# A fused convolution and attention chain: taps of the depthwise convolution, table loads, rounding and the second replication are placed anew

**Trace summary.** One profiled execution on the slowest core, in us unless ns is written; L12 is line 12 of the kernel. 1 busy time (PEld: TensorE's weight loads), 2 busy tenths in 40 slices (PEclk: granted clock), 3 DMA queues, 4 the chain that ended last, 5 costly groups with the idle time before them and its releaser, 6 DMA issues.

```text
span 357.2 us, 6436 instructions
## 1 busy us (share of the span) xinstructions
PE 319.0 (89%) x2428; PEld 216.6 (61%) x2428; DVE 231.5 (65%) x401; ACT 166.1 (47%) x332; POOL 139.2 (39%) x178
## 2 busy tenths in 40 slices
PE   7999588988989989888888879989989999999886
PEld 7477344334344443434334338778989999889876
DVE  3589477878778797887865663435756314364586
ACT  2353755756677575756667530014022302484410
POOL 3507567887648385584878832000000000000000
PEclk9999679999999999999999999999999998999999
DMA  5530200000100003940000004000000000000000
GB/s 177 199 51 0 88 32 1 32 29 2 52 2 29 32 0 86 135 55 0 3 1 2 0 2 168 2 0 1 2 0 4 2 0 2 1 2 0 2 1 29
DMA packets 23712, 10.93 MB, mean 31 GB/s; under 512 B 20930, under 2 KB 21954, under 8 KB 23426
## 3 DMA queue, kind: packets, MB, share of 16 engines
q1 hardware_dynamic: 23681, 10.53, 11.4%
HBM read 8.03 MB, written 2.49 MB: 29 GB/s over the span
## 4 chain that ended last, share of the span: by engine, by line
PE 58%; DVE 22%; ACT 9%; issue 7%; POOL 2%; DMA 1%; DVEq 0%; SPq 0%; ACTq 0%
PE PS L1226 10%; PE PS L1238 8%; PE PS L1451 8%; DVE prod L676 7%; PE PS L1210 4%; PE PS L1137 4%; PE PS L1311 3%; ACT rows L990 2%; PE PS L1159 2%; PE PS L1303 2%; PE PS L1254 2%; DVE mhat L669 2%; PE PS L1513 2%; PE PS L1550 2%; PE PS L1396 1%
## 5 line engine op out<-in xcount | busy, mean ns | idle before, releaser
L676 DVE SCALAR_TENSOR_TENSOR prod<-tent_x,PS 128x1024 f32<-128x1024 f32 (+1 forms) x80 | 87.7, 1105 | 4.0 <-PE PS L1226 3.3
L1003 ACT ACTIVATE tent_x<-PS 128x512 f32<-128x512 f32 (+1 forms) x80 | 44.3, 554 | 44.1 <-PE PS L1212 43.8
L487 POOL TENSOR_SCALAR tent_x<-tent_x 128x512 f32<-128x512 f32 (+1 forms) x80 | 45.8, 581 | 39.4 <-ACT tent_x L1003 37.7
L1226 PE MATMUL PS<-mhat_hi,img_hi 64*128 64x512 f32 (+1 forms) x160 | 40.2, 497 | 13.2 <-DVE prod L676 13.0
L491 POOL TENSOR_TENSOR mhat_lo<-mhat,mhat_hi 128x512 fp32r<-128x512 f32 (+1 forms) x40 | 47.9, 1198 | 4.9 <-ACT mhat_hi L1010 2.6
L1137 PE MATMUL PS<-idle 128*128 128x128 f32 x370 | 48.5, 287 | 1.0 <-POOL idle L458 1.0
L1137 PEld LDWEIGHTS PS<-idle 128*128 128x128 f32 x370 | 46.4, 202 | 3.3 <-issue 2.1
L669 DVE SCALAR_TENSOR_TENSOR mhat<-PS,above 128x512 f32<-128x512 f32 (+1 forms) x40 | 25.4, 635 | 27.8 <-PE PS L1212 27.1
L1238 PE MATMUL PS<-prod,deform 128*32 128x512 f32 (+1 forms) x320 | 39.2, 562 | 0.0
L1210 PE MATMUL PS<-rows,tables 56*128 56x512 bf16 (+1 forms) x80 | 30.2, 378 | 8.6 <-ACT rows L990 3.6
L1210 PEld LDWEIGHTS PS<-rows,tables 56*128 56x128 bf16 x80 | 7.5, 94 | 46.2 <-issue 26.1
(11 more groups left out here) (299 smaller groups left out, 543.9 us busy)
## 6 DMA issues: line engine op xcount, KB each, us to landing
taps<-taps_dram SPq DMA_DIRECT2D x16, 120.0 KB, 3.9
cblock<-cblock_dram SPq DMA_DIRECT2D x1, 1585.5 KB, 6.8
mix<-mix_dram SPq DMA_DIRECT2D x1, 1462.0 KB, 6.2
taps_dram<-taps_half SPq DMA_DIRECT2D x4, 256.0 KB, 2.1
taps_dram<-taps_half SPq DMA_DIRECT2D x4, 224.0 KB, 2.3
deform<-deform_dram SPq DMA_DIRECT2D x1, 788.5 KB, 7.2
img<-m_plus_dram SPq DMA_DIRECT2D x1, 512.0 KB
img<-m_minus_dram SPq DMA_DIRECT2D x1, 512.0 KB
```

Source lines behind the costliest of these rows:

```text
L487: nc.gpsimd.tensor_scalar(tent, tent, -1.0, 1.0, ALU.mult, ALU.add).then_inc(tent_ready, 1)
L676: V.scalar_tensor_tensor(prod[:, q % 2, 2 * k:2 * k + 2, 0:w], tent_x[:, q % NBUF, :, 0:w], 0.0, PS[:, SUM + 2 * k:SUM + 2 * k + 2, 0:w], ...
L1003: A.activation(tent_x[:, q % NBUF, half, 0:w], PS[:, REP_X, 0:w], ACT.Abs).then_inc(dist_x_ready, 1)
L1226: last = M.matmul(PS[:, SUM + 2 * k + half, 0:w], image[g, b, k, :], points[g, q % NBUF, 0:w], start=(i == 0), stop=(i == 2))
```

**Old kernel.**

| what | value |
| --- | --- |
| time, median of 3 runs | 357.53 us (357.4 to 358.34) |
| the profiled execution | 359.37 us, its span on the core 357.2 us |
| TensorE matmul busy | 319.0 us, 89% of the span |
| VectorE busy | 231.5 us, 65% |
| ScalarE busy | 166.1 us, 47% |
| GpSimd busy | 139.2 us, 39% |
| granted TensorE clock, mean | 0.981 |
| granted clock, 40 to 50 us | 0.58 |
| chain that ended last | PE 58%, DVE 22%, ACT 9%, issue 7% |

**Task.**

```python
def _gn(v, G=32, eps=1e-05):                      # mean and variance of each channel over the image
    ...
def _forward(x, w_in, b_in, dw_w, dw_b, ln_g, ln_b, w_off, b_off, w_msk, b_msk, w_out, b_out):
    x_proj = x @ w_in + b_in
    x1 = conv_general_dilated(x, dw_w, (1, 1), [(1, 1)] * 2, feature_group_count=C) + dw_b   # depthwise 3x3
    mu = jnp.mean(x1, -1, keepdims=True)
    var = jnp.mean((x1 - mu) ** 2, -1, keepdims=True)
    x1 = (x1 - mu) * jax.lax.rsqrt(var + EPS) * ln_g + ln_b
    x1 = jax.nn.gelu(x1, approximate=False)
    offset = x1 @ w_off + b_off
    mask = jax.nn.softmax((x1 @ w_msk + b_msk).reshape(n, H, W, G, P), axis=-1)
    ...
    sampled = _grid_sample_nhwc(img, grids)       # bilinear, at 9 shifted points a pixel and group
    out = (sampled * m[..., None]).sum(2)
    return out @ w_out + b_out
...
x = x + _L0_conv_ref(_gn(x), ...)
x = _L1_conv_ref(x, ...)
t = t + _L2_attn_ref(_ln_t(t), ...)
t = t + _L2_ffn_ref(_ln_t(t), ...)                # its filters: softmax weights, sigma and phi
t = t + _L3_attn_ref(_ln_t(t), ...)
t = t + _L3_ffn_ref(_ln_t(t), ...)
```

**Modification.**

- Depthwise convolution: four taps stay matmuls (9 before); VectorE computes the other five in one tensor_scalar and four scalar_tensor_tensor passes over rows of both images together, and one matmul with the centring matrix adds them.
- The small steps on bn, w_phi and the softmax weights are placed elsewhere in VectorE's program, and so are the loads of phi.
- ScalarE clears the gaps of the point parts at the start (GpSimd did), and dummy operations on ScalarE load the tables for sqrt, gelu and exp ahead of their use.
- GpSimd's rounding remainders of images 1 to 7 are spread: 1 to 3 before the loop and 4 to 7 in chunks 1 to 4.
- In the loop two bf16 casts a unit go from VectorE to ScalarE, one chunk later; the filter pieces are computed in other chunks.
- The second replication of a chunk stands ahead of the column sum of the chunk before, not behind it.
- Dummy matmuls: 9 for 7, 6 for 14 and 1 more in the prelude, 7 for 20 before the loop.

```diff
@@ -184,6 +184,20 @@
         bias_raw = spare[:, BQ * NP * QG:]
         dw_taps = prod[:].rearrange("p a c w -> p (a c w)")[:, 0:NP * P].rearrange("p (a b) -> p a b", a=NP)
         dw_bias = sb("dw_bias", [P, 1], until=layer0)
+        PE_TAPS = 4
+
+        def tap_input(p):
+            i, j = divmod(p, 3)
+            return xn_pad[:, :, i:i + H, j:j + W]
+
+        DW_ROWS = 2 * HP - 2
+        dw_part = ln_all[:, 2:4].rearrange("p a n -> p (a n)")[:, 0:DW_ROWS * W].rearrange("p (y x) -> p y x", x=W)
+        dw_part_2 = ln_all[:, 2:4].rearrange("p a n -> p (a n)")[:, 0:2 * HP * W].rearrange("p (b n) -> p b n", b=B2)[:, :, 0:T]
+
+        def tap_rows(p):
+            i, j = divmod(p, 3)
+            return xn_pad[:].rearrange("p b y x -> p (b y) x")[:, i:i + DW_ROWS, j:j + W]
+
@@ -306,8 +320,10 @@
             sem("dw_taps_ready"), sem("dw_bias_ps"), sem("dw_bias_ready"), sem("centre_ps"), sem("centred"), sem("squared"), sem("var_ps"))
         std_ready, rstd_ready, rstd_ps, normed, gelu_ready = (
             sem("std_ready"), sem("rstd_ready"), sem("rstd_ps"), sem("normed"), sem("gelu_ready"))
+        dw_part_ready = sem("dw_part_ready")
         mxy_ps, mxy_ready, logit_ready, exp_ready = (
             sem("mxy_ps"), sem("mxy_ready"), sem("logit_ready"), sem("exp_ready"))
+        weighted_ready = sem("weighted_ready")
         first_parts, high_parts, rest_ready, mid_parts, low_parts = (
             sem("first_parts"), sem("high_parts"), sem("rest_ready"), sem("mid_parts"), sem("low_parts"))
@@ -368,14 +384,16 @@
         TURN_AT = 2
-        TAPS_AT = {b * NCH + k: (j,) for j, (b, k) in enumerate((b, k) for b in range(1, 5) for k in range(TURN_AT))}
+        TAPS_AT = {b * NCH + k: (j,) for j, (b, k) in
+                   enumerate((b, k) for b in range(1, 6) for k in range(TURN_AT) if 1 <= NCH * (b - 1) + k <= 20 and (b, k) != (5, 1))}
+        IMAGE_AT = {1: 4, 2: 5, 3: 6, 4: 7}
         LOGIT_AT = {NCH * (u - 2) + 1: u for u in range(2, B)}
         EXP_AT = {q + 1: u for q, u in LOGIT_AT.items()}
         HIGH_AT = {0: 1, **{q + 2: u for q, u in LOGIT_AT.items()}}
         MID_AT = {q + 1: u for q, u in HIGH_AT.items()}
-        MIX_AT = (4, 7, 8, 9)
+        MIX_AT = (7, 8, 9, 10)
         TAPS_SPLIT_AT = tuple(range(30, 38))
         TAPS_PIECE = sum(SEGS) // 16 * 4 * C // len(TAPS_SPLIT_AT)
@@ -405,15 +423,6 @@
                 sp.dma_start(w_out[i * C:i * C + 8, :], src).then_inc(w_out_loaded, 16)
             sp.dma_start(cblock[:], cblock_in).then_inc(cblock_loaded, 16)
-            sp.wait_ge(spec_loaded, 16)
-            at = SEGS[0] // 2
-            for slot in range(1, NI):
-                n = SEGS[slot] // 2
-                for par in range(2):
-                    cols = slice(SPEC["phi"].start + par * HALF_ROWS + at, SPEC["phi"].start + par * HALF_ROWS + at + n)
-                    src = spec_in[slot * 32:(slot + 1) * 32, cols].unsqueeze(0).broadcast_to([slot, 32, n])
-                    sp.dma_start(spec[0:slot * 32, cols], src).then_inc(phi_loaded, 16)
-                at += n
...
@@ -462,22 +480,19 @@
             nc.gpsimd.memset(w_out[:], 0.0).then_inc(tables_zero, 1)
             nc.gpsimd.memset(tables[:], 0.0).then_inc(tables_zero, 1)
             nc.gpsimd.memset(img[:], 0.0).then_inc(img_zero, 1)
-            pool.wait_ge(xn_ready, B2)
-            points = parts[:].rearrange("t q n p r -> t (q n p) r")
-            gaps = points[:, :, 0:3 * STRIP].rearrange("t a (i r) -> t a i r", i=3)[:, :, :, 3 * G:STRIP]
-            nc.gpsimd.memset(gaps, 0.0).then_inc(gaps_zero, 1)
-            nc.gpsimd.memset(points[:, :, 3 * STRIP:LANES], 0.0).then_inc(gaps_zero, 1)
-            pool.wait_ge(gaps_zero, 2)
-            nc.gpsimd.memset(parts[:, :, :, :, ONE_ROW:ONE_ROW + 1], 1.0).then_inc(ones_set, 1)
-
             pool.wait_ge(deform_loaded, 16)
             given, asked = (v.rearrange("p (a i g) -> p a i g", i=3, g=G) for v in (d_("w_cat"), w_cat))
             for to, i in ((0, 0), (1, 2), (2, 1)):
                 nc.gpsimd.tensor_copy(asked[:, :, to], given[:, :, i]).then_inc(w_cat_ready, 1)
-            for b in range(B):
+            def image_rest(b):
                 pool.wait_ge(img_hi_ready, b + 1)
                 nc.gpsimd.tensor_tensor(img_lo[:, b], img[:, b], img_hi[:, b].bitcast(F32), ALU.subtract).then_inc(img_lo_ready, 1)
+
+            image_rest(0)
+            pool.wait_ge(first_parts, 1)
+            for b in range(1, 4):
+                image_rest(b)
             for q, (b, k) in enumerate(chunks):
@@ -491,8 +506,10 @@
                 nc.gpsimd.tensor_tensor(mhat_lo[:, q % NBUF, 0:w], mhat[:, q % 2, 0:w], mhat_hi[:, q % NBUF, 0:w].bitcast(F32),
                                         ALU.subtract).then_inc(mhat_lo_ready, 1)
-                if q - AHEAD in HIGH_AT:
-                    u = HIGH_AT[q - AHEAD]
+                if q in IMAGE_AT:
+                    image_rest(IMAGE_AT[q])
+                if HIGH_AT.get(q - AHEAD) == 1 or HIGH_AT.get(q - AHEAD - 1, 0) > 1:
+                    u = HIGH_AT.get(q - AHEAD - 1) or 1
                     src, hi, mid, lo = points_of(u)
                     pool.wait_ge(high_parts, u)
                     if u == 2:
@@ -500,8 +517,8 @@
                     elif u > 2:
                         pool.wait_ge(low_parts, u - 2)
                     nc.gpsimd.tensor_tensor(left_of(u), src, hi, ALU.subtract).then_inc(rest_ready, 1)
-                if q - AHEAD in MID_AT:
-                    u = MID_AT[q - AHEAD]
+                if MID_AT.get(q - AHEAD) == 1 or MID_AT.get(q - AHEAD - 1, 0) > 1:
+                    u = 1 if MID_AT.get(q - AHEAD) == 1 else MID_AT[q - AHEAD - 1]
                     src, hi, mid, lo = points_of(u)
                     pool.wait_ge(mid_parts, u)
@@ -542,8 +559,8 @@
             dve.wait_ge(early_loaded, 16)
-            V.tensor_tensor(dw_taps, e_("centre").unsqueeze(1).broadcast_to([P, NP, P]),
-                            e_("dw_w").unsqueeze(2).broadcast_to([P, NP, P]), ALU.mult).then_inc(dw_taps_ready, 1)
+            V.tensor_tensor(dw_taps[:, 0:PE_TAPS], e_("centre").unsqueeze(1).broadcast_to([P, PE_TAPS, P]),
+                            e_("dw_w")[:, 0:PE_TAPS].unsqueeze(2).broadcast_to([P, PE_TAPS, P]), ALU.mult).then_inc(dw_taps_ready, 1)
             dve.wait_ge(xA_ps, 1)
@@ -561,15 +578,17 @@
                                 xA[:, b2 * T:(b2 + 1) * T].rearrange("p (y x) -> p y x", x=W),
                                 gn_mv[:, b2, 0:1], gn_rstd[:, b2:b2 + 1], ALU.subtract, ALU.mult).then_inc(xn_ready, 1)
+            dve.wait_ge(xn_ready, B2)
             dve.wait_ge(spec_loaded, 16)
             step(V.tensor_tensor(w_soft[:], z_("log_w"), z_("gumbel"), ALU.add))
             step(V.tensor_reduce(w_max[:], w_soft[:], AX.X, ALU.max))
             V.tensor_scalar(w_soft[:], w_soft[:], w_max[:], None, ALU.subtract).then_inc(w_logit, 1)
-
-
-            dve.wait_ge(cblock_loaded, 16)
-            gain, shift, mean, var = (c_("bn").rearrange("p (a l) -> p a l", a=4)[:, i] for i in range(4))
-            V.tensor_scalar(bn_std[:], var, 1e-3, None, ALU.add).then_inc(bn_var, 1)
+            step(V.tensor_scalar(dw_part, tap_rows(PE_TAPS), e_("dw_w")[:, PE_TAPS:PE_TAPS + 1], None, ALU.mult))
+            for p in range(PE_TAPS + 1, NP):
+                last = V.scalar_tensor_tensor(dw_part, tap_rows(p), e_("dw_w")[:, p:p + 1], dw_part, ALU.mult, ALU.add)
+                if p < NP - 1:
+                    step(last)
+            last.then_inc(dw_part_ready, 1)
             dve.wait_ge(w_exp, 1)
             step(V.tensor_reduce(w_sum[:], w_soft[:], AX.X, ALU.add))
             step(V.reciprocal(w_sum[:], w_sum[:]))
@@ -586,9 +606,6 @@
             step(V.tensor_tensor(w_own[:, 0:NI - 1], z_("active")[:, 0:NI - 1], z_("active")[:, 1:NI], ALU.subtract))
             step(V.tensor_tensor(w_hot[:], w_hot[:], w_own[:], ALU.mult))
             step(V.tensor_reduce(w_coef[:], w_hot[:], AX.X, ALU.add))
-            dve.wait_ge(sigma_ready, 2)
-            dve.wait_ge(phi_loaded, 16 * 2 * (NI - 1))
-            V.tensor_scalar(w_phi[:], z_("phi"), w_coef[:], w_sigma[:], ALU.mult, ALU.mult).then_inc(w_phi_ready, 1)
             dve.wait_ge(std_ready, 1)
             step(V.reciprocal(ln_rstd[:], ln_std[:]))
@@ -596,6 +613,9 @@
                 n = slice(b2 * NB * BQ // 2, (b2 + 1) * NB * BQ // 2)
                 V.tensor_copy(ln_rows.rearrange("t (n c) -> t n c", c=C)[:, n],
                               ln_rstd[:, n].unsqueeze(2).broadcast_to([P, NB * BQ // 2, C])).then_inc(rstd_ready, 1)
+            gain, shift, mean, var = (c_("bn").rearrange("p (a l) -> p a l", a=4)[:, i] for i in range(4))
+            dve.wait_ge(cblock_loaded, 16)
+            V.tensor_scalar(bn_std[:], var, 1e-3, None, ALU.add).then_inc(bn_var, 1)
             dve.wait_ge(tables_zero, 2)
             dve.wait_ge(spread_loaded, 16 * 5)
```

(114 more changed lines are left out.)

**After the run.** Change in run time: +1.5%.

The changed kernel takes 362.99 us (median of 4 runs, 362.24 to 364.54) against 357.93 us for the kernel before beside it: a ratio of 1.0146, 95% interval 1.0107 to 1.0185. It is slower by about 5 us. The profiled execution took 363.06 us, its span is 360.9 us.

What follows compares the result with a forecast made beforehand. It took one serial chain to bound the part ahead of the loop and a nearly full TensorE to bound the loop. 357.5 - 4.3 (prelude) - 5.5 (loop) = 347.7 us, range 341.5 to 353.

Steps and rivals of the forecast that it cites:

- The prelude: Ahead of the loop, one serial chain was taken to decide; the changes there were to give minus 4.3 us.
- five taps on VectorE and the square root's table loaded early: Ahead of the loop: convolution done at 14.3 instead of 18.3 us, VectorE's five passes taking about 3.4 us; minus 4.0 us.
- the norm's steps moved: Ahead of the loop: taking the norm's five small steps out of the way gives some 0.3 us more.
- the spectral table's load would hold VectorE: Ahead of the loop: this load lands only at 9.47 us, so the early square-root table cannot give its full gain.
- the loop's net: In the loop, TensorE nearly full: fewer waits against one new wait, a gain mostly in the last batches, about 5.5 us.
- an end to the waits for VectorE's products: In the loop: the second replication ahead of the column sum ends most of TensorE's waits, 8.0 us of 115.
- a new wait for ScalarE of 0.3 us a chunk: In the loop: ScalarE's reading holds TensorE 1.26 us, the row sum covers 0.97 us, leaving about 0.3 us a chunk.
- VectorE's 0.6 us of idle time a chunk before the tent in y: In the loop: VectorE stands 16.2 us there, nearly all for the second replication; the earlier replication ends most of it.
- strongest way to slower: In the loop: 0.3 us of new wait on all 40 chunks, 12 us, product waits staying: 365 us; slower 0.05.

**Why the prediction was wrong.**

**The main cause.** The kernel got slower because the second replication was put ahead of the column sum. It writes the two PSUM banks that the first replication filled, so it must wait until ScalarE has read them, and the column sum had been the work that hid this. That order alone, put into the kernel before, made it 2.3% slower (367.6 us); undone in the changed kernel, it gave 356.4 us, 0.65% under the kernel before. In the trace of the order alone the second replication waits 20.6 us in the loop for the tent in x (0.8 us before).

**The prelude: the size came out, partly by luck.** The prediction gave it minus 4.3 us: five taps on VectorE and the square root's table loaded early, 4.0 us, and the norm's steps moved, 0.3 us. The second product of the first chunk starts at 42.62 instead of 47.38 us, 4.8 us earlier, but other terms make up the sum. The convolution is done 3.5 us earlier: the five passes of VectorE took 3.7 us where 3.4 was taken, the last matmul 1.14 us where 0.87 was taken, and the prediction's own terms add up to 14.4 us, not 14.3. That the spectral table's load would hold VectorE was right: its small steps start at 9.29 us. Moving the norm's steps gave nothing: the lead is 3.4 us before them and behind them. Instead they now stand, with the pass on w_phi, ahead of the first tent in y, which starts 1.0 us after its replication has ended; before, it started at once.

Two gains had no term in the prediction. VectorE splits the first points in four passes, before in 3.7 us and after in 2.1 us. From the two timelines, before and then after (start us, us, engine, line, names, [idle before]):

```profile
27.98 6.69 POOL L480 TENSOR_TENSOR img_lo<-img,img_hi 128x256 fp32r<-128x256 f32 x8 [13.65 <-ACT img_hi L1021]
29.67 0.80 DVE L658 CAST parts<-mxy 128x432 bf16<-128x432 f32 x1
30.50 1.02 DVE L659 TENSOR_TENSOR rest<-mxy,parts 128x432 f32<-128x432 f32 x1
```

```profile
25.37 0.73 POOL L490 TENSOR_TENSOR img_lo<-img,img_hi 128x256 fp32r<-128x256 f32 x1 [15.62 <-ACT img_hi L1065]
26.29 0.39 DVE L684 CAST parts<-mxy 128x432 bf16<-128x432 f32 x1
26.71 0.61 DVE L685 TENSOR_TENSOR rest<-mxy,parts 128x432 f32<-128x432 f32 x1
```

Before, GpSimd works on its rounding remainders during all four passes; after, it does one remainder ahead of them and the others behind them. That is 1.6 us. The dummy matmuls ahead of the loop held the first transposes back by another 0.9 us; with 7 of them for 20, put into the kernel before alone, these transposes start 1.0 us earlier. The first replication so starts at 30.30 instead of 36.20 us, 5.9 us earlier. Of this 1.1 us is given back on the way to the loop, 0.6 us of it where TensorE stands for the late tent in y.

**The step that failed: the loop's net.** The prediction saw both sides, an end to the waits for VectorE's products and a new wait for ScalarE of 0.3 us a chunk, and forecast a net gain of 5.5 us, without a sum for it. In the trace after, its two sides come to a net loss of 8.2 us, and put into the kernel before alone the order cost 8.3 us. Three things in that step were wrong.

- The new wait was mis-sized. It took the whole row sum, 0.97 us, as cover for a reading of 1.26 us. The row sum's first matmuls start 0.04 us behind the replication's and overlap it; from the end of the replication only 0.69 us of row sum are left. So the wait is 1.27 - 0.69 = 0.58 us, twice the forecast. Where the row sum is that of a short chunk of 256 points it covers less, and the wait is 1.04 us, about once an image. In all TensorE waits in 28 of the loop's 38 second replications, 18 times for 0.57 or 0.58 us, 19.9 us in the loop where it was 0.8 us. With no matmul as cover the wait was the full 1.27 us and the kernel took 394.5 us.
- The gain was bounded and the sum went past it. On the page of before, TensorE waits 13.0 us for VectorE's products, and nothing else that the earlier replication can end. Even 0.3 us in 40 chunks, 12 us, would have used nearly all of that up; measured, 19.1 us of new waits stand against 10.9 us got back (13.0 to 2.1).
- VectorE's 0.6 us of idle time a chunk before the tent in y was read as a price. It was slack: VectorE is 65% busy, TensorE 89%. And it did not end: the tent in y waits 21.6 us in the loop, where it waited 22.6 us, and the products wait 14.7 us on TensorE, where they waited 3.3 us before.

**The other side: named, and almost the case.** The prediction's strongest way to slower was that the new wait falls on all 40 chunks: 365 us with the waits for products staying. It had the right wait. That 365 is near the measured 363 us is luck: the new waits were 19.1 us and not 12 us, and the waits for products did not stay but shrank by 10.9 us. It was given a chance of 0.05.

**What stays open.** The rest of the change, without the order, gained 2.3 us where the prelude alone gained 4.8. The clock is one candidate that the trace shows, in the changed kernel with the second replication put back behind the column sum (us, TensorE busy, granted clock, DMA share, GB/s):

```profile
34.00:36.00 2.00, 0.61 (x2) 0.50 0.00 0
...
44.00:46.00 2.00, 2.00 (x10) 0.50 0.00 0
46.00:48.00 2.00, 2.00 (x14) 0.60 0.00 0
48.00:50.00 2.00, 1.07 (x10) 1.00 0.02 4
```

TensorE runs at 1.2 GHz from about 34 to 48 us; in the kernel before from about 38 to 48 us. The clock comes back at about the same time though the loop starts 4.8 us sooner, so more of the first image is computed at half rate: the last column sum of that image is read at 65.89 us against 69.32 us, 3.4 us ahead instead of 4.8. In the second image TensorE waits 1.3 us for GpSimd's filter inputs (0.5 us before), and the lead is 1.6 us. Whole runs point the same way. Of ten runs with the order put back five had a mean granted clock of 0.971, and of 13 runs of the kernel before none was under 0.976; among runs at 0.976 the means of three and three are 356.2 and 360.3 us, a gain of 4.1 us. But no run isolates the clock: changing the number of dummy matmuls ahead of the loop, either way, made no measurable difference to the time, and it moved the first transposes as well as the clock. The wait for GpSimd was not put to a run of its own, and neither were the casts, the filter pieces and GpSimd's remainders.

**What to carry to other kernels.**

Before a matmul that overwrites a bank is moved forward, add up what stands between it and the matmul that filled the bank, from the end of the first, and compare it with the time that the reader needs, for the shortest chunk too: what is missing becomes a wait in the turns of the loop, and here it fell on the fullest engine. The most that the move can give is the idle time of the bound engine that it ends (13.0 us here), not that of the engine that is fed earlier. If both numbers are close, swap just these two blocks in the old kernel before anything else is merged with them.

**What the runs showed of the hardware.**

Splitting a group of matmuls that write different groups of 32 partitions side by side doesn't split its time: two of four products took 1.05 us where the four took 1.06 us, and with both halves in each chunk TensorE was busy for 25.6 us more (338.3 for 312.7 us).

VectorE's passes over 128x432 took 1.7 to 2 times as long while GpSimd was at work. The two casts took 0.80 and 0.79 us beside it before, and 0.39 us each after, where it stood. With the order put back, GpSimd was busy from 25.27 to 26.10 us, and the same cast took 0.80 us at 25.54 us and 0.39 us at 27.01 us. That is read from traces; no run changed it alone.

Dummy matmuls are not free when work becomes ready behind them: 20 for 7 of them moved the first transposes from 28.10 to 30.80 us.

The time also follows the granted clock from run to run: with the order undone the spread was 354.0 to 358.0 us, the fastest run at a mean granted clock of 0.985 and the slowest at 0.971.
